# A vision layer on one core: which of two VectorE instructions comes first in each step of the attention loop

## The chip, the cores and the metric

The kernel runs on one core of one Trainium2 chip. The metric is the device time of one execution in microseconds (us); lower is better. The core's engines have short names: PE is TensorE (matmuls; PEld its weight loads), DVE VectorE, ACT ScalarE, POOL GpSimd, SP the engine that issues DMAs. Each works through its own list of instructions in order and waits on semaphores for the others.

## The reference

The input is 64 images of 224x224. Each is cut into 196 patches, projected to 192 features, and a class token is put in front, which gives 197 tokens. Then, cut to what matters:

```python
h = h + attention(layernorm(h))   # 4 experts, 12 heads of 16, causal window of 64
h = h + ffn(layernorm(h))         # gelu, 192 -> 768 -> 192, one of 4 experts per token

# attention, for each expert e
scores = where(mask, q @ k.T / 4, -1e30)
o = softmax(scores) @ v
outs.append(o @ wo[e].T)
fused = concatenate(outs); return silu(fused @ w_gate.T) * (fused @ w_up.T)
```

## The kernel before

A hardware loop (L714) runs 32 times, with two images at a time. It holds the whole attention block, the routing of the pair before and the patch projection of the pair after. Behind the loop, a second stage runs the chosen expert over tiles of 384 tokens (from L1270). The change touches the loop alone.

Attention is cut into 56 units. A group g of six heads has seven of them (PER, L60, and `unit_of`, L90): four that cover 128 queries, three heads and one image each (kind 0), two for the later 64 queries of an image, six heads, rows of two half blocks together (kind 1), and one small unit for the last five queries (kind 2). There are 8 groups. Values are split into a high and a low fp16 half, so that products keep the precision of fp32.

Each engine walks through steps s = 0, 1, ..., and each step handles several units at different lags (L666):

- PE (L879): scores of unit s into bank s % 3 (`scores`, L752), extra matmuls placed by step (values, transposes of z and o, patches), the transposes of the probabilities of unit s - 2 (`turn_p`, L783) into one of three other banks, then the products with v of unit s - 5 or s - 6 (`times_v`, L797) into the output bank.
- ACT (L959): copy of the transposed probabilities of unit s - 3 to fp16, the high half (L965), then exp of the scores of unit s, one instruction per head (L973).
- DVE (L1091): the low half of unit s - 4, transposed probabilities minus the high half (L1095), the row minimum of the scores of unit s (L1103), which is the bias of exp, then other work by step: the low half of a projection (`project_lo`, L305), the copy of a finished window out of the output bank (`take_o`, L1062), the reciprocal (`invert_o`, L1069), statistics, routing, the embedding add (L403).
- POOL: sums and divides the outputs (L1017, L1023) and spreads queries (L1034).

The waits that tie them, besides those in the functions printed below: `scores` of a unit waits for exp of the unit three before (its bank), and the first kind 1 unit for the spread queries. `turn_p` of a unit waits for its exp and for the low half of the unit three before (its bank). `times_v` waits for the low half of its own unit, and with the first unit of a window (units 0 and 4 of a group) for `take_o` of the window before. Windows end with units 3 and 6 of a group, so `take_o` stands in the steps whose number modulo 7 is 2 and 5, and `invert_o` in those with 3 and 6. These are the lines of `times_v`:

```python
pe.wait_ge(S["pt_lo"], u + 1)
...
if u % PER in (0, 4):
    w = 2 * g + (u % PER == 4)
    if w >= 1:
        pe.wait_ge(S["o_copied"], w)
```

`turn_o` (L836, at steps 37, 40 and 43 for blocks 0, 1 and 2) waits for the second embedding add at block 0, and for the low half of the block before at the others. `logits` waits for the second z2 low half (L364).

Of the kernel before, what the change touches and what calls it, by code (L numbers as in the profile page):

```python
# [19 lines left out]
ALU = mybir.AluOpType  # L20
# [40 lines left out]
UNITS = G * PER  # L61
# [39 lines left out]
def vit_layer(nc, x_t, wp, tok_bias, wqkv, wo, wgu, gate_w, gate_bc, w1, b1, w2, b2, ident, mask_id,  # L101
# [4 lines left out]
    with ExitStack() as ctx:  # L106
# [108 lines left out]
        S = {n: sem(n) for n in names}  # L215
# [89 lines left out]
        def project_lo(dve, n, first=0):  # L305

            dve.wait_ge(S["proj_hi"], n - first + 1)
            nc.vector.scalar_tensor_tensor(out=proj_target(n, 1), in0=proj_src(n), scalar=proj_scale(n),  # L308
                                           in1=proj_target(n, 0), op0=ALU.mult, op1=ALU.subtract
                                           ).then_inc(S["proj_lo"], 1)  # L310
# [335 lines left out]
        def turned_probs(u):  # L646

            kind, t = unit_of(u)[1], bank[T_BANK + u % TR]
            if kind == 0:
                return t[:, 0:HU * 128]  # L650
            if kind == 1:
                return t[:, 0:HG * WIN].rearrange("p (h q) -> p h q", h=HG)
            return t[0:UKN[2], 0:RQ * REST].rearrange("p (h q) -> p h q", h=RQ)

        def probs(u, hl):

            kind = unit_of(u)[1]
            if kind == 0:
                return pt[:, u % PR, hl]
            return pt_late[:, u % PR, hl, :, REST:LATE] if kind == 1 else pt_rest[0:UKN[2], hl, :, 0:REST]  # L660
# [5 lines left out]
        LAG_T, LAG_HI, LAG_LO, LAG_PV = 2, 3, 4, 5  # L666
# [47 lines left out]
        with nc.Fori(0, STEPS, hint_back_edge=True) as i:  # L714
            with nc.Block(no_gpsimd_drain=True) as block:
# [337 lines left out]
                @block.vector  # L1053
                def _(dve):
                    chain = Chain(dve)

                    def take_o(w):
                        rows = ROWS[w % 2]
                        dve.wait_ge(S["pv_mm"], window_end(w))
                        if w >= 2:  # L1060
                            dve.wait_ge(S["o_ready"], w - 1)
                        nc.vector.tensor_copy(o_raw[0:rows, w % 2], o_bank(rows)).then_inc(S["o_copied"], 1)  # L1062

                    def invert_o(w):
                        rows = ROWS[w % 2]
                        dve.wait_ge(S["o_copied"], w + 1)
                        if w >= 2:
                            dve.wait_ge(S["o_ready"], w - 1)
                        nc.vector.reciprocal(o_rcp[0:rows, w % 2], o_raw[0:rows, w % 2, :, :, 2 * HD:VW]  # L1069
                                             ).then_inc(S["o_rcp_ready"], 1)  # L1070

                    def ot_low(e, blk):
                        dve.wait_ge(S["ot_hi"], 3 * e + blk + 1)
                        nc.vector.tensor_tensor(ot[:, 3 * e + blk, 1, :], ot_bank(e, blk)[:, 0:TP],
                                                ot[:, 3 * e + blk, 0, :], ALU.subtract).then_inc(S["ot_lo"], 1)

                    def residual(tt):
                        rows = tile_of(tt)[3]
                        sg, gu, gu_psum = sig[0:rows, tt, :], gated[0:rows, tt, :], bank[GU_BANKS[tt]]
                        dve.wait_ge(S["sig_ready"], tt + 1)  # L1080
                        chain(nc.vector.scalar_tensor_tensor(out=gu, in0=sg, scalar=1.0,
                                                             in1=gu_psum[0:rows, D:2 * D], op0=ALU.add,
                                                             op1=ALU.mult))
                        chain(nc.vector.scalar_tensor_tensor(out=gu, in0=gu_psum[0:rows, 0:D],
                                                             scalar=0.5 * INV * INV, in1=gu, op0=ALU.mult,
                                                             op1=ALU.mult))
                        if tt == 0:
                            dve.wait_ge(scat, 64 * i + 64)
                        nc.vector.tensor_tensor(h[0:rows, tt, :], h_in[0:rows, tt, :], gu, ALU.add)

                    for s in range(UNITS + LAG_LO):  # L1091
                        u = s - LAG_LO
                        if 0 <= u < UNITS:
                            dve.wait_ge(S["pt_hi"], u + 1)
                            nc.vector.tensor_tensor(probs(u, 1), turned_probs(u), probs(u, 0), ALU.subtract  # L1095
                                                    ).then_inc(S["pt_lo"], 1)
                        if s < UNITS:
                            kind = unit_of(s)[1]
                            rows, n = UROWS[kind], UHEADS[kind] * UKN[kind]
                            ps = split_heads(bank[s % SR][0:rows, 0:n], kind)  # L1100
                            least = smin[0:rows, s % XR, 0:UHEADS[kind]]
                            dve.wait_ge(S["scores_mm"], s + 1)
                            nc.vector.tensor_reduce(least, ps, AX_X, ALU.min).then_inc(S["min_ready"], 1)  # L1103
                        for n in V_STEPS.get(s - LAG_V, ()):
                            project_lo(dve, n)
                        w = window_at(s, LAG_OC)
                        if w is not None:
                            take_o(w)
                        w = window_at(s, LAG_OR)
                        if w is not None:  # L1110
                            invert_o(w)
                        if s in Z2_MOMENTS:
                            moments(chain, h, Z2_MOMENTS[s])
                        for tt in Z2_NORMS.get(s, ()):
                            normalise(dve, 0, h, z2, "z2_ready", tt)
                        if s - OT_LO in Z2_TURNS:
                            low_of(dve, OT_BANK, Z2_TURNS[s - OT_LO], zt2, "z2t_hi", "z2t_lo")
                        if s == AT_WEIGH:
                            weigh(dve, chain, OT_BANK)
                        if s == AT_CHOOSE:  # L1120
                            choose(dve, chain)
                        if s == AT_PLACE:
                            place(dve, chain)
                        if s == AT_RANK:
                            rank(dve, chain)
                        done = [n for n in patch_at(s - PATCH_LAG) if (n + 1) % (2 * PATCH_PARTS) == 0]
                        for n in done:
                            half = n // (2 * PATCH_PARTS)
                            if half == 0:
                                dve.wait_ge(S["h_moved"], 1)  # L1130
                            dve.wait_ge(S["patch_mm"], 2 * half + 2)
                            add_token_bias(half).then_inc(S["embedded"], 1)
                        if s in Z1_MOMENTS:
                            dve.wait_ge(S["embedded"], Z1_MOMENTS[s] // 2 + 1)
                            moments(chain, h_next, Z1_MOMENTS[s])
                        for tt in Z1_NORMS.get(s, ()):
                            normalise(dve, 1, h_next, z, "z1_ready", tt)
                        if s - OT_LO in OT_STEPS:
                            ot_low(0, OT_STEPS[s - OT_LO])
                        if s - OT_LO in Z1_TURNS:  # L1140
                            low_of(dve, OT_BANK, Z1_TURNS[s - OT_LO], zt1, "z1t_hi", "z1t_lo")

                    take_o(2 * G - 1)
                    invert_o(2 * G - 1)
                    project_lo(dve, NV)
                    for blk in range(OB // 2):
                        ot_low(1, blk)
                    project_lo(dve, NV + 1)
                    project_lo(dve, NV + 2)
                    for tt in range(4):  # L1150
                        residual(tt)
                        for n in GATE_PROJ[tt]:
                            project_lo(dve, n)
                        for k in GATE_CAST[tt]:
                            dve.wait_ge(S["x_hi"], k + 1)
                            nc.vector.tensor_tensor(x_s[:, 1, k], x_raw[:, k], x_s[:, 0, k], ALU.subtract)
                    for n in range(NV + 8, len(proj)):
                        project_lo(dve, n)
# [343 lines left out]
```

## Time and profile before

| | us |
|---|---|
| median of 3 runs | 4149.01 (4147.17 to 4149.49) |
| the profiled execution's own time | 4147.17 |
| its span, first to last instruction | 4145.3 |
| PE busy | 3738.1 (90%) |
| PEld busy | 2926.8 (71%) |
| DVE busy | 3221.5 (78%) |
| ACT busy | 2705.1 (65%) |
| POOL busy | 1100.6 (27%) |
| granted TensorE clock, mean | 0.977 |

The profile is of one execution. The busy times are sums over the span. On DVE and ACT, neighbouring instructions can overlap by a few hundredths of a microsecond, so the distance between two starts is shorter than the duration shown. PE's matmuls are pipelined and their ends are modelled; their starts are what to read. "Idle before" is time in which an engine had nothing running just ahead of an instruction, and the releaser is the one whose semaphore came last by the profile, which is not always the one that was waited for.

### The profile page before, as it was taken

How to read it: one execution, taken by the hardware profiler on the slowest of the kernel's cores; microseconds unless marked ns; L12 is line 12 of the kernel's file. 1: busy time of each engine (PE TensorE's matmuls, PEld its weight loads, DVE VectorE, ACT ScalarE, POOL GpSimd, SP SyncE). 2: the span in 40 equal slices, each digit the busy share in tenths (PEclk: the TensorE clock that was granted, in tenths of full speed). 3: DMA queues.
4: the chain of work that ended last, by engine and by line, in shares of the span. 5: the costliest groups of instructions: out<-in, count | busy, mean ns of one | idle time of the engine just before them, and what ended most of it. 6: DMA issues, size and time to landing. Idle time of an engine off the chain costs nothing. (4 is left out here: it accounts for less than half of the span.)

```text
span 4145.3 us, 125211 instructions
## 1 busy us (share of the span) xinstructions
PE 3738.1 (90%) x46314; PEld 2926.8 (71%) x46314; DVE 3221.5 (78%) x8302; ACT 2705.1 (65%) x8257; POOL 1100.6 (27%) x1976
## 2 busy tenths in 40 slices
PE   3899999999999999999999999999999999969998
PEld 2777777777777777777777777777777777756776
DVE  4888777787778788777887888888888888866665
ACT  2677666666667777666666667777776667643433
POOL 0222222222222222222222222222222222222222
PEclk7999999999999999999999999999999999989999
DMA  5122222212222222222221222222222222216664
GB/s 195 49 59 59 58 57 54 53 40 51 53 54 55 54 59 59 59 58 55 54 49 43 54 54 54 55 54 59 59 59 59 59 56 55 53 53 207 214 207 151
DMA packets 251462, 298.89 MB, mean 72 GB/s; under 512 B 57273, under 2 KB 234019, under 8 KB 241362
## 3 DMA queue, kind: packets, MB, share of 16 engines
q1 hardware_dynamic: 232114, 262.59, 23.8%
q0 software_dynamic: 18912, 29.35, 2.1%
q8 instruction: 412, 6.75, 0.7%
q14 instruction: 24, 0.20, 0.0%
HBM read 123.50 MB, written 39.28 MB: 39 GB/s over the span
## 5 line engine op out<-in xcount | busy, mean ns | idle before, releaser
L973 ACT ACTIVATE p_s<-bank,smin 128x128 f32<-128x128 f32 (+1 forms) x4864 | 1447.7, 368 | 571.6 <-DVE smin L1103 560.6
L1103 DVE TENSOR_REDUCE smin<-bank 128x3 f32<-128x384 f32 (+1 forms) x1792 | 898.7, 502 | 330.5 <-PE bank L778 314.9
L793 PE MATMUL bank<-ident_s,p_s 128*128 128x128 f32 (+1 forms) x4864 | 834.9, 275 | 82.5 <-DVE pt_f L1095 35.2
L1017 POOL TENSOR_TENSOR w_s<-o_raw 128x192 f32<-128x192 f32 (+1 forms) x512 | 308.2, 602 | 1364.5 <-DVE o_raw L1062 1363.1
L793 PEld LDWEIGHTS bank<-ident_s,p_s 128*128 128x128 f32 (+1 forms) x4864 | 539.6, 139 | 170.4 <-ACT p_s L973 114.6
L763 PE MATMUL bank<-masks_s,mask_id_s 128*128 128x384 f16 (+1 forms) x1792 | 548.6, 306 | 75.7 <-PEq L1160 61.6
L1095 DVE TENSOR_TENSOR pt_f<-bank,pt_f 128x384 f16<-128x384 f32 x1024 | 562.8, 550 | 20.8
L965 ACT CAST pt_f<-bank 128x384 f16<-128x384 f32 x1024 | 510.0, 498 | 0.0
L850 PE MATMUL bank<-wgu_s,w_s 128*128 128x384 f16 (+1 forms) x2304 | 410.8, 326 | 0.0
L254 PE MATMUL bank<-zt,wqkv_s 128*128 128x394 f16 x1980 | 370.2, 330 | 6.5 <-DVE kt_f L308 2.6
L778 PE MATMUL bank<-stacks_f 128*128 128x128 f16 (+1 forms) x2048 | 340.1, 248 | 0.0
L1095 DVE TENSOR_TENSOR w_s<-bank,w_s 128x384 f16<-128x384 f32 (+1 forms) x768 | 333.0, 437 | 4.1
L1062 DVE COPY o_raw<-bank 128x396 f32<-128x396 f32 (+1 forms) x512 | 285.1, 557 | 64.1 <-PE bank L830 64.1
L1034 POOL COPY w_s<-stacks_f 96x384 f16<-96x384 f16 x256 | 129.9, 507 | 744.4 <-POOLq L1160 714.6
L850 PEld LDWEIGHTS bank<-wgu_s,w_s 128*128 128x128 f16 (+1 forms) x2304 | 236.3, 105 | 122.6
L254 PE MATMUL bank<-wqkv_s,zt 128*128 128x384 f16 x1280 | 271.9, 357 | 52.8 <-DVE v_f L308 52.8
L965 ACT CAST w_s<-bank 128x384 f16<-128x384 f32 (+1 forms) x768 | 303.7, 400 | 23.6 <-PE bank L815 14.8
L338 PE MATMUL bank<-wp_s,x_s 128*69 128x192 f16 (+1 forms) x2376 | 261.3, 247 | 41.7 <-PEq L483 41.0
L254 PEld LDWEIGHTS bank<-zt,wqkv_s 128*128 128x128 f16 x1980 | 188.6, 97 | 148.6 <-DVE kt_f L308 18.0
L822 PEld LDWEIGHTS bank<-v_f,w_s 128*69 128x69 f16 x6144 | 234.6, 116 | 81.6 <-issue 78.0
L1023 POOL TENSOR_TENSOR w_s<-w_s,o_rcp 128x192 f32<-128x192 f32 (+1 forms) x512 | 260.9, 510 | 88.5 <-DVE o_rcp L1069 80.9
L815 PE MATMUL bank<-v_f,pt_f 128*128 128x33 f16 x6144 | 274.1, 178 | 6.1
(134 smaller groups left out, 6437.5 us busy)
## 6 DMA issues: line engine op xcount, KB each, us to landing
stacks_f<-qt_f SPq DMA_DIRECT2D x771, 73.9 KB, 2.1
stacks_f<-kt_f SPq DMA_DIRECT2D x1542, 36.9 KB, 2.1
wx_t<-wx_d SPq DMA_DIRECT2D x36, 1344.0 KB
x_raw<-x_t_dram SPq DMA_DIRECT2D x34, 1182.0 KB
rec_t<-rec_d SPq DMA_DIRECT2D x36, 582.0 KB, 3.9
v_f<-v_f SPq DMA_DIRECT2D x64, 194.9 KB
stacks_f<-w_dram SPq DMA_DIRECT2D x2, 1536.0 KB
wx_d<-w_s SPq DMA_DIRECT2D x8, 384.0 KB
```

The source lines that it names most:

```text
L254: mm = nc.tensor.matmul(psum, stat, mov, start=(n == 0), stop=(n == len(passes) - 1))
L763: nc.tensor.matmul(ps, mask_id_s[:, 0:rows], masks_s[:, m0:m0 + n], start=True, stop=False)
L778: mm = nc.tensor.matmul(ps[:, j0 * 128:j1 * 128], queries, kst[:, g % KS, h0 + j0:h0 + j1, k0:k0 + 128], start=False, stop=(j1 == HU and h ...
L793: mm = nc.tensor.transpose(turned[0:kn, j * rows:j * rows + rows], p_slot(u)[:, j * kn:j * kn + kn], ident_s[0:rows, 0:rows])
L815: mm = nc.tensor.matmul(o[:, h], probs(u, hl)[:, j * 128:j * 128 + 128], v[:, img, 0, HG * g + h, :], start=(hl == 0), stop=(hl == 1))
L850: mm = nc.tensor.matmul(bank[GU_BANKS[tt]][0:rows, 0:2 * D], ot[:, b, zi, c0:c0 + rows], wgu_s[:, s, b, :], start=(b == 0 and s == zi == 0 ...
L965: nc.scalar.copy(probs(u, 0), turned_probs(u)).then_inc(S["pt_hi"], 1)
L973: ins = nc.scalar.activation(p_slot(s)[:, j * kn:j * kn + kn], bank[s % SR][0:rows, j * kn:j * kn + kn], ACT.Exp, scale=-1.0, bias=smin[0: ...
L1017: nc.gpsimd.tensor_tensor(mine, o_raw[0:rows, w % 2, :, :, 0:HD], o_raw[0:rows, w % 2, :, :, HD:2 * HD], ALU.add).then_inc(S["o_summed"], 1)
L1062: nc.vector.tensor_copy(o_raw[0:rows, w % 2], o_bank(rows)).then_inc(S["o_copied"], 1)
L1095: nc.vector.tensor_tensor(probs(u, 1), turned_probs(u), probs(u, 0), ALU.subtract).then_inc(S["pt_lo"], 1)
L1103: nc.vector.tensor_reduce(least, ps, AX_X, ALU.min).then_inc(S["min_ready"], 1)
```

## The change

In DVE's loop over the steps, the subtraction that makes the low half of unit s - 4 moves from the front of the step to behind the minimum of unit s and behind the low half of the projection. Its wait on ACT's high half moves with it. No instruction, wait or buffer is added or removed, and the other engines' lists are as before.

```diff
                     for s in range(UNITS + LAG_LO):
-                        u = s - LAG_LO
-                        if 0 <= u < UNITS:
-                            dve.wait_ge(S["pt_hi"], u + 1)
-                            nc.vector.tensor_tensor(probs(u, 1), turned_probs(u), probs(u, 0), ALU.subtract
-                                                    ).then_inc(S["pt_lo"], 1)
                         if s < UNITS:
...
                             nc.vector.tensor_reduce(least, ps, AX_X, ALU.min).then_inc(S["min_ready"], 1)
                         for n in V_STEPS.get(s - LAG_V, ()):
                             project_lo(dve, n)
+                        u = s - LAG_LO
+                        if 0 <= u < UNITS:
+                            dve.wait_ge(S["pt_hi"], u + 1)
+                            nc.vector.tensor_tensor(probs(u, 1), turned_probs(u), probs(u, 0), ALU.subtract
+                                                    ).then_inc(S["pt_lo"], 1)
                         w = window_at(s, LAG_OC)
                         if w is not None:
                             take_o(w)
```

## Rows read from the trace of the kernel before

**Rows 1.** The page's first part: span, busy us (share) xinstructions.

```profile
span 4145.3 us, 125211 instructions
...
PE 3738.1 (90%) x46314; PEld 2926.8 (71%) x46314; DVE 3221.5 (78%) x8302; ACT 2705.1 (65%) x8257; POOL 1100.6 (27%) x1976
```

**Rows 2.** Costliest groups, whole span: busy, mean ns, idle time before and its releaser.

```profile
L973 ACT ACTIVATE p_s<-bank,smin 128x128 f32<-128x128 f32 (+1 forms) x4864 | 1447.7, 368 | 571.6 <-DVE smin L1103 560.6
L1103 DVE TENSOR_REDUCE smin<-bank 128x3 f32<-128x384 f32 (+1 forms) x1792 | 898.7, 502 | 330.5 <-PE bank L778 314.9
L793 PE MATMUL bank<-ident_s,p_s 128*128 128x128 f32 (+1 forms) x4864 | 834.9, 275 | 82.5 <-DVE pt_f L1095 35.2
...
L1095 DVE TENSOR_TENSOR pt_f<-bank,pt_f 128x384 f16<-128x384 f32 x1024 | 562.8, 550 | 20.8
...
L1095 DVE TENSOR_TENSOR w_s<-bank,w_s 128x384 f16<-128x384 f32 (+1 forms) x768 | 333.0, 437 | 4.1
```

**Rows 3.** Timeline (start us, duration us): DVE's last copy of two neighbouring iterations.

```profile
2000.75 0.57 DVE L1062 COPY o_raw<-bank 69x396 f32<-69x396 f32 x1 [2.00 <-PE bank L830]
...
2113.39 0.57 DVE L1062 COPY o_raw<-bank 69x396 f32<-69x396 f32 x1 [2.00 <-PE bank L830]
```

**Rows 4.** Timeline, DVE in the fifth group and at the next step 5.

```profile
2077.71 0.56 DVE L1103 TENSOR_REDUCE smin<-bank 128x3 f32<-128x384 f32 x1 [1.12 <-PE bank L778]
2078.19 0.56 DVE L1062 COPY o_raw<-bank 69x396 f32<-69x396 f32 x1
2078.66 0.54 DVE L1095 TENSOR_TENSOR pt_f<-bank,pt_f 128x384 f16<-128x384 f32 x1
...
2081.07 0.54 DVE L1095 TENSOR_TENSOR w_s<-bank,w_s 128x384 f16<-128x384 f32 x1
2081.73 0.56 DVE L1103 TENSOR_REDUCE smin<-bank 128x3 f32<-128x384 f32 x1
...
2082.66 0.54 DVE L1095 TENSOR_TENSOR w_s<-bank,w_s 128x384 f16<-128x384 f32 x1
2083.13 0.54 DVE L1103 TENSOR_REDUCE smin<-bank 128x3 f32<-128x384 f32 x1
2083.59 0.56 DVE L1062 COPY o_raw<-bank 128x396 f32<-128x396 f32 x1
...
2087.46 0.56 DVE L1103 TENSOR_REDUCE smin<-bank 128x3 f32<-128x384 f32 x1
```

**Rows 5.** Timeline, PE from step 2 of the fifth group to scores of step 5.

```profile
2082.12 0.55 PE L793 MATMUL bank<-ident_s,p_s 128*128 128x128 f32 x3
2082.80 0.56 PE L841 MATMUL bank<-ident_s,w_s 128*128 128x128 f32 x4
2083.20 0.33 PE L763 MATMUL bank<-masks_s,mask_id_s 128*128 128x384 f16 x1
...
2084.30 0.87 PE L822 MATMUL bank<-v_f,w_s 128*69 128x33 f16 x21 [0.27 <-DVE w_s L1095]
...
2086.76 0.32 PE L763 MATMUL bank<-masks_s,mask_id_s 128*128 128x384 f16 x1
```

**Rows 6.** Timeline, the second group: copies of steps 5 and 2, and PE.

```profile
2049.05 0.56 DVE L1062 COPY o_raw<-bank 69x396 f32<-69x396 f32 x1
...
2049.83 0.46 PE L815 MATMUL bank<-v_f,pt_f 128*128 128x33 f16 x12
...
2052.12 0.65 PE L254 MATMUL bank<-gate_s,zt 128*128 128x4 f16 x20 [0.68 <-DVE zt L364]
...
2053.96 0.56 DVE L1062 COPY o_raw<-bank 128x396 f32<-128x396 f32 x1
...
2054.67 0.49 PE L822 MATMUL bank<-v_f,w_s 128*69 128x33 f16 x10
```

**Rows 7.** Timeline, PE in the first group and at the end of the loop.

```profile
2039.35 0.82 PE L254 MATMUL bank<-wqkv_s,zt 128*128 128x384 f16 x4 [1.46 <-DVE v_f L308]
...
2109.87 0.22 PE L793 MATMUL bank<-ident_s,p_s 65*68 65x65 f32 x1 [0.85 <-DVE pt_f L1095]
```

## The prediction

> **What bounds the kernel now.** The page's totals come first [rows 1]: PE is busy 90% of the span, DVE 78%, ACT 65%. No engine is full over the whole run, so the question is which one each stretch waits for. The costliest groups [rows 2] show where the idle time lies. Exp on ACT (L973) waits 560.6 us for the minimum that DVE reduces at L1103. That reduction in turn waits 314.9 us for PE's scores. The transposes (L793) have 82.5 us of idle time ahead of them on the matmul row. The moved subtraction (L1095) has almost none, 20.8 + 4.1 us. Taken alone, these rows would say that smin is what is missing.
>
> The timeline in one iteration says more. An iteration takes 112.64 us [rows 3], and 32 of them make 3604 of the 4145 us. It has 56 attention units in eight groups of seven steps. I call a step by its place in the group, 0 to 6, and write R for the reduction of a step, L for the subtraction of the unit four steps back, C for the copy of the output bank to o_raw (steps 2 and 5) and I for the reciprocal behind it (steps 3 and 6). DVE takes them in order, and a busy stretch shows starts 0.46 to 0.48 us apart: R at 2083.13, C at 2083.59 [rows 4].
>
> In the fifth group DVE idles 1.12 us before R of step 5 (2077.71), then runs almost without a hole until C of step 2 of the sixth (2083.59): R C L R I ... L R L R, an embedding add, L R C. The only hole is 0.19 us ahead of R at 2081.73. PE takes over there: its L822 matmul starts 0.71 us after that C starts (2084.30) [rows 4, 5]. In the second group it is 2053.96 to 2054.67, again 0.71 [rows 6]. The profile names L1095 as the releaser, but that matmul needs the bank that C empties, and C ends 0.15 us ahead of it. From there PE has no idle time until the scores of the next step 5 (2086.76), whose R starts at 2087.46. So one group is one loop: **R5, DVE's queue, C2, PE's values of steps 3 and 4, scores of step 5, R5.** DVE sets the time of the one half, PE of the other. DVE's idle time before R5 is the PE half.
>
> **The change part by part.** No instruction is added or removed, no wait is added. Within every step L goes behind R and behind project_lo.
>
> *R itself.* From a wait before R5 on, the old order runs R5 C L6 R6 I L0 R0 L1 R1 L2 R2 C2. The new one runs R5 L5 C R6 L6 I R0 L0 R1 L1 R2 L2 C2. Exactly one L lies between two neighbouring R in both. So R6 to R2 come at the same time after R5 as before: 0 us of gain for exp, though exp is what the move puts first.
>
> *L and C.* In the old order L5 is done while DVE waits for the scores; that wait (1.12 us in [rows 4]) hides it. In the new order it stands behind the wait, in the DVE half of the loop. C2 therefore comes one L later, 0.47 us (the spacing of full-width instructions in [rows 4]). The wait before R5 grows by as much and pays nothing back, because PE ends it. This term comes once in each group that has both an R5 and a following C2.
>
> *PE waiting for L.* At busy steps L now starts one R and one L later, about 0.93 us. PE's transpose of a step waits for the L of the step before. In the fifth group, L of step 1 was first in its step, R at 2081.73; now R 2081.73, L 2082.20, done 2082.75, transpose about 2082.85 instead of 2082.12 [rows 4, 5]. L841 waits for the embedding add, which moves behind L to 2082.67, so it starts 0.55 later, 2083.35. Scores of step 3 follow at 2083.75 instead of 2083.20. The R they feed is not due before 2084.53 anyway (C2 at 2084.06, plus 0.47). The next transpose waits for L of step 2, done at about 2084.15, and has 0.6 us until L822. L822 still waits for C: 2083.59 + 0.47 + 0.71 = 2084.77. So here the late L fits beneath the late C, and the group costs 0.47.
>
> The second group is the other bound [rows 6]. C of step 5 (2049.05) moves by 0.47 to 2049.52, and L815, which needs its bank, can start at 2050.23 instead of 2049.83: 0.40 late. The scores behind it pass this on to R0. PE then idles for the z2 low part (0.68 us at 2052.12 already), which stands in DVE's queue behind R0 and L0 and comes about 0.5 late. Scores of step 2 are late by that; R2 waits for them, and L now stands between R2 and C2, 0.47 more. C2 moves by 0.95 to 1.0.
>
> *Count.* The first group is neutral. Its project_lo now stands ahead of L, and PE waits 1.46 us for one of these [rows 7], so it gains 0.47 and loses it again before its C2. The second to the seventh pay. I take 0.58 for each of the six: nearer to 0.47, since most groups resemble the fifth and only the second has the logits, but above it, since every L is now late. The eighth group ends the unit loop. No R follows, L catches up and only the last transpose, which waits for L at 2109.87 already [rows 7], is moved; I take 0.16, between 0 and 0.47. Sum: 6 x 0.58 + 0.16 = 3.64 us an iteration, x 32 = 116 us. Against the profiled execution's own 4147.17 us (span 4145.3, median of three 4149.01, so 1.84 above it) that is 4263.6, and 4265 on the median's scale.
>
> *Gains left in the sum at nothing.* The 24.9 us of idle time before L [rows 2] is waiting for ACT's cast. It can go, as L now comes later. At most 0.78 us an iteration; I count none, because R is now first in its step and then waits for its scores in the same place. It makes the lower bound: 6 x 0.47 - 0.78 = 2.04, or 65 us, and if the hole at 2081.73 has its like in each group, 47 us. Upper bound: all six as dear as the second, 6 x 0.95 + 0.47 = 6.2, or 197 us.
>
> The spacing of DVE's instructions deserves a word. The row shows R lasting 0.54 and its successor starting after 0.46 [rows 4]. The Trainium skill, "VectorE: DVE Perf Modes", section "The DRAIN you can't avoid", says that the next Vector instruction does not start until the pipeline is empty, with an exception for one that is not held. Priced at the full 0.55 instead of the spacing, the six added L would be an estimated 15 us dearer. The trace's starts decide for the spacing.
>
> **Rivals.**
>
> *Faster: exp is fed earlier.* Where the scores are ready before L starts, R can start 0.47 sooner, and ACT has 560.6 us of waiting for it [rows 2]. This wins if DVE is not what spaces the loop from R5 to C2, or if PE's transposes really are the limit. Priced: the 0.78 us of waits before L plus 0.47 of the first group, x 32 = 40 us off, 4109. For it: PE does idle for p_s (L793). Against: one L between neighbouring R, whatever the order, and no DVE idle in that half. It decides from the point at which the C2-gated L822 disappears. The Trainium skill, "Perfetto Trace Analysis", section "Optimization Strategy", advises finding the gaps of the most-contended engine and making what they wait for start sooner. By that advice on the largest row of waits, the edit should pay; here the row's wait is a result of the loop. Chance 0.09.
>
> *No change.* The added L vanishes in slack between C2 and L822, and PE sets the whole. 4149. Against it, 0.71 us after C in both groups shown. Chance 0.05.
>
> *Slower still: PE's late transposes chain.* The transpose of [rows 5] moves by 0.73 (2082.12 to 2082.85). If half of that a group, 0.37, is not under C's shift but passes on through the scores to R, it is 6 x 0.37 x 32 = 71 us on top, 4334; between the forecast and the upper bound, 4290 to 4345. For it: each L is late by 0.93. Against: PE's transposes are at work one step ahead of what DVE needs. Chance 0.13.
>
> *Slower, but holes take some of it in.* This is the lower bound, with the waits before L gone: 4195 to 4235. Chance 0.18.
>
> The forecast itself, 4235 to 4290, has 0.55. The range 4195 to 4330 leaves out most of the faster and no-change cases. A difference of 0.2% (8 us) is about what a measurement can tell from none; slower by more has 0.86, within 0.05, faster 0.09.
>
> **What would show it.** In the new trace: L822 still starts about 0.7 us after each C2; DVE's wait before R5 grows by about half a microsecond (314.9 us in all becomes over 400); between R5 and C2 there is one L more; exp's wait for smin does not shrink but grows; PE's waits for L1095 ahead of L793 grow from 35.2 us [rows 2]. The iteration is 116 instead of 112.6 us. I would be wrong if L822 is no longer bound to C2, if R0 to R2 come sooner after R5 than now, or if PE's new waits for L push the scores past the DVE queue in most groups.

## The result and the profile after

The changed kernel takes 4273.63 us (median of 5 runs, 4272.68 to 4274.17), beside 4149.49 us for the kernel before on the same chip (4147.17 to 4153.8). The ratio is 1.0298 (95% interval 1.0285 to 1.031). That is 124 us slower. The forecast was 4264 us.

The page of the kernel after, its span, totals and costliest groups (columns as in [rows 1, 2]). The reduction R is now L1098 and the subtraction L is L1104:

```profile
span 4272.6 us, 125211 instructions
...
PE 3771.8 (88%) x46314; PEld 2927.1 (69%) x46314; DVE 3212.4 (75%) x8302; ACT 2734.5 (64%) x8257; POOL 1100.4 (26%) x1976
...
L973 ACT ACTIVATE p_s<-bank,smin 128x128 f32<-128x128 f32 (+1 forms) x4864 | 1442.2, 365 | 663.8 <-DVE smin L1098 648.1
L1098 DVE TENSOR_REDUCE smin<-bank 128x3 f32<-128x384 f32 (+1 forms) x1792 | 903.5, 504 | 501.5 <-PE bank L778 482.3
L793 PE MATMUL bank<-ident_s,p_s 128*128 128x128 f32 (+1 forms) x4864 | 830.3, 274 | 244.4 <-DVE pt_f L1104 135.1
...
L1104 DVE TENSOR_TENSOR pt_f<-bank,pt_f 128x384 f16<-128x384 f32 x1024 | 559.0, 546 | 1.0
```

DVE does the same work in about the same busy time (3212.4 against 3221.5 us). Only its idle time grew. (PE's busy time rose by 33.7 us with as many instructions; its ends are modelled, and nothing here rests on it.) DVE's waits for scores went from 314.9 to 482.3 us, and exp's waits for smin from 560.6 to 648.1 us, although the edit put smin first. The waits ahead of L fell from 20.8 to 1.0 us, as the prediction said they might; the kernel is slower all the same.

To see where an iteration grew, it is divided into stretches at three kinds of DVE instruction, in the prediction's letters: R0 at its start, the R5 of each group, and the C2 that follows that R5 (it stands in step 2 of the next group, and is counted here with the group whose window it copies). The starts of all such records give these means over the 32 iterations, in us (groups 1 to 8; gaps 1 to 7, each from C2 of a group to R5 of the next):

| | before | after | added |
|---|---|---|---|
| R0 to the first R5 | 11.11 | 10.62 | -0.49 |
| R5 to C2, groups 1 to 4 | 6.43 5.39 5.56 5.52 | 6.89 6.34 6.13 5.97 | 0.46 0.95 0.57 0.45 |
| R5 to C2, groups 5 to 8 | 5.88 5.98 5.19 3.86 | 6.35 6.44 5.70 4.26 | 0.47 0.46 0.51 0.40 |
| C2 to the next R5, sum of 7 | 28.48 | 28.75 | 0.27 |
| C2 of group 8 to the last C | 2.82 | 2.82 | 0.00 |
| last C to the next R0 | 25.86 | 25.78 | -0.08 |

The added parts sum to 3.97 us. The spans differ by 4272.6 - 4145.3 = 127.3 us, or 3.98 for each of 32 iterations, so the loop holds the whole difference.

The fifth group of one iteration after, timeline of DVE and PE (start us, duration us, last the idle time before and its releaser), the counterpart of [rows 4, 5]:

```profile
2021.47 0.56 DVE L1098 TENSOR_REDUCE smin<-bank 128x3 f32<-128x384 f32 x1 [1.05 <-PE bank L778]
2021.95 0.55 DVE L1104 TENSOR_TENSOR pt_f<-bank,pt_f 128x384 f16<-128x384 f32 x1
...
2026.66 0.52 PE L793 MATMUL bank<-ident_s,p_s 128*128 128x128 f32 x3 [0.43 <-DVE w_s L1104]
2026.89 0.54 DVE L1098 TENSOR_REDUCE smin<-bank 128x3 f32<-128x384 f32 x1
...
2027.36 0.54 DVE L1104 TENSOR_TENSOR w_s<-bank,w_s 128x384 f16<-128x384 f32 x1
...
2027.82 0.55 DVE L1062 COPY o_raw<-bank 128x396 f32<-128x396 f32 x1
2028.04 0.52 PE L793 MATMUL bank<-ident_s,p_s 128*128 128x128 f32 x3
...
2028.52 0.97 PE L822 MATMUL bank<-v_f,w_s 128*69 128x33 f16 x24
...
2030.11 0.56 DVE L1098 TENSOR_REDUCE smin<-bank 128x3 f32<-128x384 f32 x1 [0.58 <-PE bank L778]
2030.58 0.55 DVE L1104 TENSOR_TENSOR pt_f<-bank,pt_f 128x384 f16<-128x384 f32 x1
```

R5 to C2 takes 6.35 us here (2021.47 to 2027.82); in [rows 4] it is 5.88. L822 again starts 0.70 us behind C2. R2 comes 5.42 us behind R5 in both kernels (2026.89 here, 2083.13 in [rows 4]); what is new is the L between R2 and C2. The new idle time of DVE stands in the half that PE sets: summed over the seven gaps from C2 to R5, DVE's idle time went from 4.86 to 8.82 us an iteration, 3.96 more. L5 left this half, where it filled a wait, and stands in the other one. The new idle time shows ahead of R4 (0.58 here) and not ahead of R5, whose wait is 1.05 where it was 1.12 in [rows 4].

### The profile page after: what moved, and what is told of

It reads as the page before. It is cut to its first block and busy times, and to the rows that moved or that the text cites. A ratio compares the mean times of both kernels' runs of the same rounds, so it can differ in the third digit from the quotient of the medians.

```text
span 4272.6 us, 125211 instructions
## 1 busy us (share of the span) xinstructions
PE 3771.8 (88%) x46314; PEld 2927.1 (69%) x46314; DVE 3212.4 (75%) x8302; ACT 2734.5 (64%) x8257; POOL 1100.4 (26%) x1976
## 5 line engine op out<-in xcount | busy, mean ns | idle before, releaser
L973 ACT ACTIVATE p_s<-bank,smin 128x128 f32<-128x128 f32 (+1 forms) x4864 | 1442.2, 365 | 663.8 <-DVE smin L1098 648.1
L1098 DVE TENSOR_REDUCE smin<-bank 128x3 f32<-128x384 f32 (+1 forms) x1792 | 903.5, 504 | 501.5 <-PE bank L778 482.3
L793 PE MATMUL bank<-ident_s,p_s 128*128 128x128 f32 (+1 forms) x4864 | 830.3, 274 | 244.4 <-DVE pt_f L1104 135.1
L1104 DVE TENSOR_TENSOR pt_f<-bank,pt_f 128x384 f16<-128x384 f32 x1024 | 559.0, 546 | 1.0
L1104 DVE TENSOR_TENSOR w_s<-bank,w_s 128x384 f16<-128x384 f32 (+1 forms) x768 | 331.2, 435 | 0.0
L338 PE MATMUL bank<-wp_s,x_s 128*69 128x192 f16 (+1 forms) x2376 | 262.2, 247 | 42.5 <-PEq L483 41.1
L1359 ACT ACTIVATE gel<-bank,b_t 128x384 f32<-128x384 f32 x216 | 125.2, 580 | 229.7 <-PE bank L254 223.1
```

Of the source, the lines that this page charges most:

```text
L793: mm = nc.tensor.transpose(turned[0:kn, j * rows:j * rows + rows], p_slot(u)[:, j * kn:j * kn + kn], ident_s[0:rows, 0:rows])
L973: ins = nc.scalar.activation(p_slot(s)[:, j * kn:j * kn + kn], bank[s % SR][0:rows, j * kn:j * kn + kn], ACT.Exp, scale=-1.0, bias=smin[0: ...
```

## The experiments

"Early" means L ahead of R, as before; "late" means behind R and project_lo. Ratios are against the kernel before on the same chip, with 95% intervals. Stretches are those of the table above.

**One part at a time: which late L costs.** Four kernels make L late in some steps of a group only. Their edit is this, with a different condition in each (`s % PER == 5`, `!= 5`, `in (0, 1, 2)`, `== 6`):

```diff
+                    def low_half(s):
                         u = s - LAG_LO
                         if 0 <= u < UNITS:
...
+                    for s in range(UNITS + LAG_LO):
+                        if s % PER != 5:
+                            low_half(s)
                         if s < UNITS:
...
                         for n in V_STEPS.get(s - LAG_V, ()):
                             project_lo(dve, n)
+                        if s % PER == 5:
+                            low_half(s)
```

Late in step 5 alone:

> The subtraction L goes behind R and project_lo only in steps 5 of each group; in the six other steps it stays first, as in the kernel before. Loop theory (the L of step 5 enters DVE's stretch from R5 to C2, which PE waits for): 0.47 us in each of six groups and about 0.3 in the last, 3.1 us an iteration, x 32 = 100 us: about 4250, most of the whole change's 124. Rival, late L in general (PE's transposes wait for the low halves of all steps): one late L of seven should cost about a seventh of 124, 18 us: under 4180.

Measured 4241.69 us, ratio 1.0199 (1.016 to 1.0239), with single runs from 4231.73 to 4264.42. The whole is near what I expected, but by luck: the order costs 1.78 us an iteration (57 us, table below) where 3.1 was expected, and most of the rest is TensorE's clock, told in the last section. It is also well above the 18 us of the rival.

Late in every step but 5:

> The complement: L behind R and project_lo in all steps but 5. Loop theory: the number of L between R5 and C2 is as before, so only the second group's chain over the z2 low half and small waits of PE are left, 0.3 to 0.9 us an iteration: 4155 to 4180. Rival, late L in general: six sevenths of 124 us, about 4255. Faster rival (exp fed earlier is worth something once the L of step 5 is out of the way): below 4140.

Measured 4252.12 us, ratio 1.0236 (1.0204 to 1.0268). My theory, that L5 alone pays, falls: 0.3 to 0.9 us an iteration was expected and 3.32 came. The rival's figure was right.

Late in steps 0 to 2:

> L behind R only in steps 0, 1 and 2, first elsewhere. Filler theory: R0 and R1 wait for scores by up to 0.2 us already, L behind them delays PE's transposes of steps 1 to 3, and C2 keeps its place behind L2 and R2; 0.2 to 0.5 us in the groups with the logits and the embedding adds, little elsewhere: 4160 to 4190. Chain rival (late L delays transposes, scores and R in turn): with three late L in a row this should show nearly the whole loss, above 4230.

Measured 4208.85 us, ratio 1.0136 (1.0119 to 1.0152), more than expected.

Late in step 6:

> L behind R only in step 6, first elsewhere. After the complement cost 101 us I hold that each L is filler for a wait of DVE on PE's scores: with L5 first, the wait opens ahead of the small R6, whose scores follow only 0.6 us behind those of step 5, and L6 stands behind it. In the complement that hole was 0.22 to 0.3 us. I expect 0.3 us in the three patch groups and 0.15 in the rest, 1.5 us an iteration: 4180 to 4205. Rival (the complement's loss comes from steps 0 to 4, not from 6): 4149 to 4160.

Measured 4163.22 us, ratio 1.0028 (1.0018 to 1.0039), less than expected and just above the rival's range.

What each adds to the kernel before, us an iteration. The last column but one is the stretch from R0 to the first R5, which takes 10.13 or about 11.6 us in the kernel before by the clock (last section); it is compared at the fast kind. C2 of group 8 to the last C is left out, as it changes by the clock alone:

| late in | R5 to C2, groups 1 to 8 | sum | C2 to R5 | R0 to the first R5 | all |
|---|---|---|---|---|---|
| all (the change) | 0.46 0.95 0.57 0.45 0.47 0.46 0.51 0.40 | 4.27 | 0.27 | -0.47 | 4.07 |
| step 5 | 0.00 0.21 0.48 0.01 0.29 0.47 0.46 0.40 | 2.31 | -0.06 | -0.47 | 1.78 |
| steps 0 to 2 | 0.46 0.58 0.15 0.45 0.47 0.00 0.05 0.00 | 2.15 | 0.20 | 0.00 | 2.35 |
| all but 5 | 0.46 0.48 0.11 0.45 0.47 -0.01 0.04 0.00 | 1.99 | 1.33 | 0.00 | 3.32 |
| step 6 | 0.00 0.00 0.16 0.00 0.13 0.17 0.00 0.00 | 0.45 | 0.00 | 0.00 | 0.45 |

A little under half of the cost is L5's and the rest that of L0 to L2: 1.78 + 2.35 = 4.13, where the change has 4.07. The -0.47 is L5 as well: the first R5 of an iteration has no wait ahead of it, so it starts one L sooner when L5 leaves that place. (The 1.33 of "all but 5" is a cost of its own: a late L4 and an early L5 both stand between R4 and R5, so in groups 2, 3 and 6 R5 starts 0.93, 1.28 and 1.00 us behind the first matmul of its scores, where it was 0.69 to 0.75.) The groups differ. Groups 6, 7 and 8 pay for L5, groups 1 and 4 for an L of steps 0 to 2. Groups 2 and 3 pay in part for either. The fifth pays 0.47 for the late L0 to L2, 0.29 for the late L5, and for both together only 0.47. The fourth group shows why. Timeline of DVE, kernel before, from R5 to R0:

```profile
1842.53 0.56 DVE L1103 TENSOR_REDUCE smin<-bank 128x3 f32<-128x384 f32 x1 [1.12 <-PE bank L778]
...
1844.40 0.56 DVE L1095 TENSOR_TENSOR pt_f<-bank,pt_f 128x384 f16<-128x384 f32 x1
1845.24 0.56 DVE L1103 TENSOR_REDUCE smin<-bank 128x3 f32<-128x384 f32 x1 [0.27 <-PE bank L778]
```

The same with L late in step 5:

```profile
1890.65 0.56 DVE L1107 TENSOR_REDUCE smin<-bank 128x3 f32<-128x384 f32 x1 [1.58 <-PE bank L778]
1891.13 0.55 DVE L1095 TENSOR_TENSOR pt_f<-bank,pt_f 128x384 f16<-128x384 f32 x1
...
1892.81 0.49 DVE L1095 TENSOR_TENSOR pt_f<-bank,pt_f 128x384 f16<-128x384 f32 x1
1893.36 0.56 DVE L1107 TENSOR_REDUCE smin<-bank 128x3 f32<-128x384 f32 x1
```

And with L late in steps 0 to 2:

```profile
1863.70 0.56 DVE L1107 TENSOR_REDUCE smin<-bank 128x3 f32<-128x384 f32 x1 [1.12 <-PE bank L778]
...
1866.41 0.56 DVE L1107 TENSOR_REDUCE smin<-bank 128x3 f32<-128x384 f32 x1 [0.94 <-PE bank L778]
1866.89 0.55 DVE L1095 TENSOR_TENSOR pt_f<-bank,pt_f 128x384 f16<-128x384 f32 x1
```

From R5 to R0 it is 2.71 us in all three, because PE's scores set R0. A late L5 disappears in the holes in front of R0. A late L0 leaves its place in the wait for R0's scores (0.27 us of wait become 0.94) and stands behind it: 0.47 us more on the way to C2. In the sixth group DVE has hardly a hole between R5 and C2 (0.07 us), so there only L5 counts: it left the wait in front of R5. So a group pays about one L, 0.40 to 0.57 us, behind the last R on the way to C2 that waits for its scores. The rows show this for the fourth group, and the table fits it except in the second, which has the logits as well and pays 0.95, and in the third and fifth, where part of L5's cost is lost in holes.

**Does the L matter, or only the time in that place?** A memset of an unused 128 x 384 tile was put into step 5 of the kernel before, behind R (first) or ahead of it (second).

```diff
+        spare = sb1("spare", [128, HU * 128])
...
                             project_lo(dve, n)
+                        if s % PER == 5 and s < UNITS:
+                            nc.vector.memset(spare[:], 0.0)
```

> The kernel before, plus one instruction of DVE that nothing waits for (a memset of a spare 128x384 tile) in each step 5, behind R and ahead of the output copy. It lies where the moved L of step 5 lies in the changed kernel, but makes no low half go behind its R. Loop theory: its spacing d, which I expect between 0.25 and 0.47, is added to the stretch from R5 to C2 in all eight groups: 7 to 8 x d x 32 = 60 to 115 us, 4210 to 4265. Rival, it is the low halves' lateness and not DVE's queue that costs: under 4165.

Measured 4168.43 us, ratio 1.0036 (1.0023 to 1.0048). Far below what I expected of the whole.

> The same spare memset in the same steps, but ahead of R, where DVE waits for the scores of step 5. Loop theory: hidden where the wait is longer than d (0.4 to 1.1 us in the three groups with patch matmuls and at the end), partly hidden where it is about 0.2: 4 x (d - 0.2) x 32 = 10 to 35 us, 4160 to 4185, well under the place behind R. Rival, a DVE instruction costs the same in either place because DVE is full: as much as behind R.

Measured 4164.15 us, ratio 1.0023 (1.0009 to 1.0036), as expected.

Behind R, the stretches R5 to C2 grow by 0.00 0.09 0.35 0.01 0.17 0.35 0.35 0.28 us, 1.60 in all. That is the pattern of the late L5, at seven tenths of its size (1.60 to 2.31), with an instruction that reads and gates nothing. Ahead of R they shrink by 0.32 while C2 to R5 grows by 0.88, and the way to the first R5, which has no wait to fill, grows by 0.40: 0.96 in all. So the same instruction costs 1.60 behind R and 0.96 ahead of it. The place makes the difference, though ahead of R it is free only where the wait is long enough (groups 4 and 5, whose R5 waits 1.06 and 1.12 us before, and the eighth). The whole shows only about 15 of 1.60 x 32 = 51 us, for a reason outside these stretches: TensorE's clock at the start of an iteration, told in the last section.

**Is C2 what PE waits for?** In the changed kernel C was moved ahead of L, and in the kernel before ahead of R.

```diff
                             project_lo(dve, n)
+                        w = window_at(s, LAG_OC)
+                        if w is not None:
+                            take_o(w)
                         u = s - LAG_LO
...
                                                     ).then_inc(S["pt_lo"], 1)
-                        w = window_at(s, LAG_OC)
-                        if w is not None:
-                            take_o(w)
```

The same lines, in the kernel before:

```diff
                                                     ).then_inc(S["pt_lo"], 1)
+                        w = window_at(s, LAG_OC)
+                        if w is not None:
+                            take_o(w)
                         if s < UNITS:
...
                             project_lo(dve, n)
-                        w = window_at(s, LAG_OC)
-                        if w is not None:
-                            take_o(w)
```

The first, from the changed kernel:

> The changed kernel with the output copy C ahead of L in its steps: R, project_lo, C, L. C2 then starts when it did in the kernel before. If C2 alone released PE's values of step 3, this would undo the loss, about 4150. The full loop theory says no: the transposes ahead of these values wait for L of step 2, which now ends 0.47 + 0.55 after the start of C2; another 0.12 for the wait and 0.33 for the transposes put L822 1.47 after C2 instead of 0.71, so 0.76 a group against the kernel before, x 7 x 32 = 170 us: about 4320, slower than the changed kernel.

Measured 4383.21 us, ratio 1.0546 (1.0514 to 1.0579): 110 us slower than the change itself, where I expected some 46. The timeline of the fifth group in it:

```profile
1964.47 0.56 DVE L1062 COPY o_raw<-bank 128x396 f32<-128x396 f32 x1
...
1964.95 0.54 DVE L1107 TENSOR_TENSOR w_s<-bank,w_s 128x384 f16<-128x384 f32 x1
...
1965.64 0.52 PE L793 MATMUL bank<-ident_s,p_s 128*128 128x128 f32 x3 [0.60 <-DVE w_s L1107]
...
1966.00 0.97 PE L822 MATMUL bank<-v_f,w_s 128*69 128x33 f16 x24
```

Here L822 starts 1.53 us behind C2, no longer 0.70. It stands behind the transposes in PE's list, and they wait for L2: L822 comes 1.05 us behind L2's start. Each gap from C2 to R5 is about 0.8 us longer (34.31 for the seven, in the changed kernel 28.75). By the same 1.05 us, the chain through the transposes would have let L822 start at 2027.36 + 1.05 = 2028.41 in the changed kernel; it started at 2028.52. So in this group C2 set it, with only 0.11 us to spare. The rival of the chained transposes was that near, and in two groups it was there. By the starts over all iterations, L822 follows C2 by 0.70 or 0.71 us in groups 1, 2 and 5 to 7 of the changed kernel, but by 0.81 in groups 3 and 4 (before, 0.70 and 0.71). The third group of one iteration:

```profile
1310.44 0.52 PE L793 MATMUL bank<-ident_s,p_s 128*128 128x128 f32 x3 [0.56 <-DVE w_s L1104]
...
1311.13 0.66 PE L338 MATMUL bank<-wp_s,x_s 128*128 128x192 f16 x6
1311.14 0.56 DVE L1062 COPY o_raw<-bank 128x396 f32<-128x396 f32 x1
...
1311.62 0.49 PE L793 MATMUL bank<-ident_s,p_s 128*128 128x128 f32 x3
1311.95 0.98 PE L822 MATMUL bank<-v_f,w_s 128*69 128x33 f16 x24
```

PE waits 0.56 us for an L and then has no idle time until L822: here the transposes that waited and the scores and patch matmuls (L338) behind them set it, not C2, 0.10 us later.

The second, in the kernel before:

> The kernel before with C ahead of R in its steps: L, C, R. Loop theory: C5 falls into DVE's wait for the scores of step 5 and R2 leaves the stretch ahead of C2, so that stretch is up to 0.94 us shorter a group. The gain is bounded by DVE's idle time there, about 0.2 in four groups and 0.4 to 1.1 in the rest, and by exp of step 2, which now comes 0.47 later. I expect 1.5 to 3 us an iteration, 4055 to 4100. Rival, PE is already full: 4149. Rival, exp waiting for smin is what costs: R of steps 2 and 5 is later, so slower, 4149 + 2 x 0.47 x 8 x 32 x a share of a half = above 4200.

Measured 4179.09 us, ratio 1.0055 (1.0035 to 1.0076): slower where I expected faster. C2 comes earlier behind R5 (39.93 for the eight, before 43.81), and the seven gaps from C2 to R5 take 34.03 instead of 28.48. Two instructions changed sides. R2 now stands behind C2 and C5 ahead of R5, about 0.95 us more work in a gap in which, before, DVE was idle for only 0.21, 0.22 and 0.34 us in gaps 2, 5 and 6. They and the first (0.52 us idle) grow by 1.07 to 1.16 us: by all of that work, and a little idle time on top (0.42, 0.33 and 0.60 us idle now in gaps 2, 5 and 6). Gaps 3 and 4, idle for 1.50 and 1.19 us before, grow by only 0.27 and 0.25. At the fast start an iteration is 1.69 us longer (112.66 against 110.97). Part of the new idle time is DVE waiting for ACT's cast, which is now late:

```profile
L1095 DVE TENSOR_TENSOR pt_f<-bank,pt_f 128x384 f16<-128x384 f32 x1024 | 564.6, 551 | 118.7 <-ACT pt_f L965 108.8
```

To part the two moves, C went ahead of R in step 5 only (e5_copy5, condition `s % PER == 5` on the early take_o), and in step 2 only (e5_copy2):

> The kernel before with the output copy C ahead of R in step 5 alone. The pair moved together (C ahead of R in steps 2 and 5) shortened the stretch from R5 to C2 by 3.9 us an iteration and lengthened the one from C2 to R5 by 5.6, with exp of step 2 0.47 late. If the late R2 and with it exp is what lengthened it, this kernel keeps only the gain: up to 0.47 a group, less up to 0.3 where C5 itself delays R5: 1.5 to 3.5 us an iteration, 4040 to 4105, faster than the kernel before. Rival, C5 ahead of R5 is what lengthened it (C waits for PE's values of step 4, which end just ahead of the scores of step 5): 4165 to 4200.

Measured 4165.18 us, ratio 1.0017 (0.9992 to 1.0041); no difference shown in the whole, and the rival's range. The stretches do show one: R5 to C2 shrinks by 0.62 us and C2 to R5 grows by 1.15, so an iteration is 0.53 us longer (111.50 against 110.97 at the fast start).

> The kernel before with C ahead of R in step 2 alone. If the late exp of step 2 is the cost, ACT's queue (exp 2, cast, exp 3, cast, exp 4) passes 0.5 to 1 us on to R5 in the groups where DVE has little wait there: 4170 to 4220. Rival (the copy of step 5 was the cost): C2 comes 0.47 earlier, PE follows, 4050 to 4110.

Measured 4149.19 us, ratio 0.9984 (0.9953 to 1.0014); no difference shown. R5 to C2 shrinks by 3.22 us an iteration and C2 to R5 grows by 3.15. Neither expectation held. The trace shows why, and that PE does follow C2. Fifth group of one iteration:

```profile
1295.03 0.55 DVE L1062 COPY o_raw<-bank 128x396 f32<-128x396 f32 x1
...
1295.75 0.98 PE L822 MATMUL bank<-v_f,w_s 128*69 128x33 f16 x24
...
1297.43 0.56 DVE L1095 TENSOR_TENSOR pt_f<-bank,pt_f 128x384 f16<-128x384 f32 x1 [0.23 <-ACT pt_f L965]
...
1298.22 0.32 PE L763 MATMUL bank<-masks_s,mask_id_s 128*128 128x384 f16 x1
...
1299.48 0.55 DVE L1106 TENSOR_REDUCE smin<-bank 128x3 f32<-128x384 f32 x1
```

L822 starts 0.72 us behind the earlier C2, and the scores of step 5 (1298.22) follow. But R5 starts 1.26 us behind their first matmul, where it was 0.70 in [rows 4, 5], with no idle time ahead of it: R2 now stands in this half and an L waits 0.23 us for ACT's cast, so DVE's own queue sets R5. In the first four groups L822 comes 0.95 to 0.97 us behind C2: PE could use only 0.2 of the 0.47 us there. So the kernel before is close to balanced: in this order an earlier C2 gains nothing, while in the change a later one is paid in full. None of the orders tried is shown to beat the kernel before.

**The first group.** In the changed kernel L went ahead of project_lo again, still behind R:

```diff
-                        for n in V_STEPS.get(s - LAG_V, ()):
-                            project_lo(dve, n)
                         u = s - LAG_LO
                         if 0 <= u < UNITS:
...
+                        for n in V_STEPS.get(s - LAG_V, ()):
+                            project_lo(dve, n)
```

> The changed kernel with L behind R but ahead of project_lo. Only the first group has projections with an L in the same step, steps 4, 5 and 7. My prediction counted the first group as neutral because project_lo in front of L lets PE start its next values 0.47 sooner. If so, this gives that back: 0.47 x 32 = 15 us on top of the changed kernel's 124, ratio about 1.033, 4285 to 4292. Rival (the first group's shorter start comes from elsewhere): as the changed kernel, 4270 to 4278.

Measured 4289.26 us, ratio 1.0326 (1.026 to 1.0392), where the change has 1.0298. The intervals overlap, and the kernel before had medians of 4163.52 and 4149.49 beside the two, so the stretches decide. R5 to C2 of the first group is 7.36 us (in the changed kernel 6.89), of groups 2 to 8 unchanged, and R0 to the first R5 is 9.66 at the fast start in both. That project_lo stands ahead of L gains the 0.47 us that was forecast.

## Why the prediction was right, and where it was not

**The loop R5, DVE's queue, C2, PE, R5.** Shown. The move costs time where DVE sets the pace and adds idle time where PE does (3.96 us an iteration), and a memset in that place does seven tenths of what the late L5 does, in the same groups. The forecast of 3.64 us an iteration met 3.98.

**"R6 to R2 come at the same time after R5": it held.** R2 starts later behind R5 than before by 0.00 0.48 0.10 -0.02 0.00 -0.01 0.04 us in groups 1 to 7. Only the second stands out, and it was forecast by itself.

**That it is L5 which makes C2 late: wrong in part, and this is the step that failed.** "In the new order it stands behind the wait, in the DVE half of the loop. C2 therefore comes one L later." The prediction counts the L between R5 and C2 and finds L5 to be the extra one. With L late only in steps 0 to 2, the number of L between R5 and C2 is as before, and groups 1, 4 and 5 still pay 0.45 to 0.47 us; with L5 alone late, groups 1 and 4 pay nothing there. What counts is which L stand behind the last R that waits for its scores. The prediction saw such a wait for R5 and did not use those ahead of R0 and R1, although it had seen the hole at 2081.73 [rows 4]. The runs put 1.78 us of the cost on L5 and 2.35 on L0 to L2. The size of a group came out all the same, because the change makes every L late: L5 more in the count, or L2 between R2 and C2, is one L either way. That the forecast did not depend on the choice is luck.

**The terms of the sum.** Groups 2 to 7: forecast 6 x 0.58 = 3.48, measured 0.95 + 0.57 + 0.45 + 0.47 + 0.46 + 0.51 = 3.41. The fifth was to pay 0.47 and paid it. The second was to pay 0.95 to 1.0 and paid 0.95; its rows after, PE waiting for the z2 low part behind R0 and L0, are these:

```profile
1877.53 0.56 DVE L1098 TENSOR_REDUCE smin<-bank 128x3 f32<-128x384 f32 x1 [0.25 <-PE bank L778]
...
1878.00 0.55 DVE L1104 TENSOR_TENSOR pt_f<-bank,pt_f 128x384 f16<-128x384 f32 x1
1878.58 0.56 DVE L364 TENSOR_TENSOR zt<-bank,zt 64x394 f16<-64x394 f32 x1
...
1879.20 0.65 PE L254 MATMUL bank<-gate_s,zt 128*128 128x4 f16 x20 [0.90 <-DVE zt L364]
...
1880.45 0.56 DVE L1098 TENSOR_REDUCE smin<-bank 128x3 f32<-128x384 f32 x1 [0.26 <-PE bank L778]
```

The wait is 0.90 us where [rows 6] has 0.68. The first group was to be neutral: its C2 is 0.46 us later behind its R5, and that R5 comes 0.49 earlier (0.47 at the fast start). Mis-sized were the end and the gaps. The eighth group was to cost 0.16 and cost 0.40, as it too has an R5 that waits (0.72 us before), an L5 that leaves this wait, and a C2 behind them; that no R follows changes nothing in that. And the gaps from C2 to R5 were taken as fixed and grew by 0.27: 0.10 each in gaps 3 and 4, where the late transposes hold L822, and 0.07 in gap 2. With these two, 0.24 and 0.27, and the rest at -0.18, 3.64 becomes 3.97. Times 32 it is 127 us instead of 116. One sum of the prediction does not come out: a hole of 0.19 us in each of six groups would lower the bound of 65 us by 36, to 29 us, not to 47. The forecast does not use it.

**The waits.** L822 at 0.7 us behind C2: right. Total wait for scores above 400 us: 482.3. Exp's wait grows: right. Waits for L ahead of the transposes grow, 35.2 to 135.1 us: right. That they hide beneath C: right in five of seven groups, in the fifth by 0.11 us, and wrong by 0.10 us in groups 3 and 4. So that rival took its share, some 0.2 us an iteration, or 6 us, where it was priced at 71. "The wait before R5 grows by half a microsecond": wrong in place. It did not grow in the fifth group (1.12 to 1.05), and by 0.13 and 0.25 us in the seventh and eighth; most of the new idle time came ahead of other instructions, in the fifth group ahead of R4, because L4 now stands between R4 and R5.

**The faster rival** went by the largest row of waits. smin was the releaser of 560.6 us of ACT's idle time, R was put first in every step, and the row grew to 648.1 us. Both ACT's and DVE's waits came from the one loop. The Trainium skill, "Perfetto Trace Analysis", section "Optimization Strategy", advises to find the gaps of the engine that one optimizes for, the most-contended one, and to make what blocks it start sooner. In this kernel that engine is PE (busy 90%) and not ACT (65%), so the prediction took the advice at the wrong engine's row. PE's row, idle time ahead of the transposes with L1095 as the releaser, spoke against the edit, which starts L later: it went from 35.2 to 135.1 us. Read so, this trace agrees with the advice.

## What to carry to other kernels

In an in-order queue, an instruction ahead of a wait may be free because it fills it. Before moving it behind the wait, list for each pass of the loop which waits remain between the engine's release and the instruction that releases the other engine; in most groups of this kernel the moved instructions were paid for once, behind the last of them. A large "idle, released by X" row is no reason to put X first when X itself waits for something that the same loop sets. And test the place, not the instruction: a spare memset of like length shows what a slot costs (here 1.60 us an iteration behind R, 0.96 ahead). Where the clock of an engine varies between iterations, compare iterations of one kind: the whole time alone hid most of the memset's cost, and it overstated the late L5.

## What the runs showed of the hardware

**TensorE's granted clock at the start of an iteration adds a level of its own.** The stretch from R0 to the first R5 takes either about 11.6 or 10.13 us in the kernel before, in the same execution. In the profile 21 of 32 iterations have the longer one. Windows of the kernel before at the start of one of each kind (from:to, length, busy us of PE, PEld, DVE, ACT, POOL, granted clock, DMA share, GB/s):

```profile
2022.00:2026.00 4.00, 2.02 (x14) 1.04 (x12) 0.89 (x2) 0.50 (x1) 0.38 (x1) 1.00 0.00 0
2026.00:2030.00 4.00, 4.00 (x17) 2.17 (x18) 0.56 (x1) 1.61 (x5) 0.29 (x2) 0.57 0.32 71
```

```profile
2470.80:2474.80 4.00, 2.15 (x14) 1.07 (x11) 1.06 (x2) 0.50 (x1) 0.20 (x1) 1.00 0.02 4
2474.80:2478.80 4.00, 3.87 (x26) 2.47 (x27) 1.94 (x4) 2.46 (x9) 0.46 (x2) 1.00 0.31 71
```

In both, PE was about half busy in the 4 us before. In the first, the clock then stood at 0.57 on average (most of the window at 1.2 GHz, the rest at 2.4), in the second at 2.4 GHz throughout. An iteration with the slow start takes 112.65 us, one with the fast start 110.97 (medians). If all were of one kind, the whole would differ by 32 x 1.68 = 54 us. That is wider than most effects measured here, and the kernel before itself ranged from 4124.08 to 4165.5 us on one chip. The mix changes with the kernel: 21 slow starts of 32 before, 3 with the memset behind R. Other runs fit: the mean granted clock was 0.985 to 0.987 in all six with the memset, 0.973 to 0.977 in the sixteen of the kernel before beside them. Compared at the fast start, the memset costs 112.57 - 110.97 = 1.60 us an iteration, just what the stretches say. So the whole time understated it. The change costs 116.73 - 112.65 = 4.08 with slow starts and 115.08 - 110.97 = 4.11 with fast ones.

With L late in step 5, the clock fell in a second place too, behind the eighth group's last scores. The same nine matmuls, PE's timeline in the first iteration and in a later one:

```profile
197.03 1.62 PE L850 MATMUL bank<-wgu_s,w_s 128*128 128x384 f16 x9
...
890.13 2.87 PE L850 MATMUL bank<-wgu_s,w_s 128*128 128x384 f16 x9
```

```profile
890.60:892.60 2.00, 2.00 (x8) 0.99 (x7) 0.83 (x4) 0.00 (x0) 1.11 (x2) 0.50 0.03 8
```

At a granted 0.50, which is 1.2 GHz, they took 2.87 instead of 1.62 us, and C2 of group 8 to the last C took 4.44 instead of 2.82. This happened in 29 of the 32 iterations. This profile was the slowest of the four runs (4264.42 us; the fastest was 4231.73), so part of the whole time with L late in step 5 is clock and its stretches are the better measure. What decides whether the clock falls in a given iteration stays open.

**DVE's overlap depends on the pair.** R is followed by L, or by C, after 0.47 us though it lasts 0.56. The memset started only when R had ended, 0.59 us after its start, and C then 0.29 us after the memset, which lasts 0.38. Timeline of DVE with the memset behind R:

```profile
1861.41 0.56 DVE L1104 TENSOR_REDUCE smin<-bank 128x3 f32<-128x384 f32 x1
1862.00 0.38 DVE L1108 MEMSET spare<- 128x384 f32 x1
1862.29 0.50 DVE L1063 COPY o_raw<-bank 69x396 f32<-69x396 f32 x1
```

So the memset took 0.88 - 0.47 = 0.41 us of the queue in this place, not its mean 0.378 and not 0.29. The Trainium skill, "VectorE: DVE Perf Modes", section "The DRAIN you can't avoid", says that the next operation does not start until the pipe is empty unless it is not held. The trace has both: the memset starts 0.59 us behind an R of 0.56, and C in [rows 4] 0.46 us behind an R of 0.54.
